# Patch embedding by split float32r passes, streamed first images and packed transposes in an eight-core vision block

## The diff under test

Images 0 to 2 are still multiplied in float32, but each arrives in three parts, and both tiles of an image are multiplied part by part into one PSUM bank. Image 0 is now loaded through ACT's queue beside `w_tok` on SP's. Images 3 to 7 are cut: ACT writes the high part (float32r) of the whole image, DVE the rest, and PE makes three float32r passes for each chunk. `w_tok` is split once, by DVE, into `w_fc2_l`, which serves the second MLP matrix later. A third image buffer is added, which with the split halves lies in memory that other tensors (`hid`, `hid_l`, `oT_a`, the staging area) use later, so the loads of `fc1`, the preparation of `fc2` and the first layer's `oT_a` wait for the last embedding. The two tiles of an image are evicted in one DVE operation. The transposes of the last 64 channels ahead of the output projection go two token tiles at a time (two transposes in place of four), with the copies for them split by partition half and the normalised attention output written in two pieces; the transposes of `oT` take 114 rows in place of 128. The row of the second MLP bias is added in the step `const` instead of `sum`. MERGE, the order of all steps, is new throughout (two lines of eight are shown).

```diff
-IMG_PARTS = 2
+IMG_PARTS = 3
+STREAMED = 3
+BACKS = 4
...
-WORK_SETS, IMG_SLOTS = 3, 2
+WORK_SETS, IMG_SLOTS = 3, 3
 VW = HD + 1
+OW = 3 * 32 + VW + 1
...
@@ -241,7 +263,7 @@
         return 0
     if what in SCORE_STEPS or what == "res" or (what, n, branches(p)) == ("fc2", 0, 1):
         return 2
-    if what in SINGLE_STEPS or (what == "pv" and n % 2 == 0) or what == "fc1":
+    if what in SINGLE_STEPS or (what in ("pv", "tok") and n % 2 == 0) or what == "fc1":
         return 1
     return 0
...
@@ -249,13 +271,14 @@
 def keeps_bank(step):
 
     p, x, what, n = step
-    return x in "ab" and (what == "res" or (what, n, branches(p)) == ("fc2", 0, 1) or (what == "pv" and n % 2 == 0) or (what == "fc1" and branches(p) == 3 and n >= 12))
+    return x in "ab" and (what == "res" or (what, n, branches(p)) == ("fc2", 0, 1) or (what in ("pv", "tok") and n % 2 == 0)
+                         or (what == "fc1" and branches(p) == 3 and n >= 12))
 
 
 def frees_bank(step):
 
     p, x, what, n = step
-    return x in "ab" and (what in ("ot", "out") or (what == "fc1" and branches(p) == 3 and n < 6))
+    return x in "ab" and (what in ("ot", "out") or (what == "tok" and n % 2 == 1) or (what == "fc1" and branches(p) == 3 and n < 6))
 
 
...
+S R Q3 A2 R A4 Q T S2 A E R2 Q A S E2 A2 E2 T A3 S Q2 E T I E R E R A3 I S I E2 I2 T A3 E3 A B A2 B A2 B I B A2 B Q A2 S
+B I M R E B3 E R I A3 E A E2 I S I A M A F T E3 A3 I E F A E2 F2 E2 A R I2 F R E2 M F A3 F3 M A2 I A I M E I A E I2 E2 A
...
@@ -490,7 +518,11 @@
         gum = sb("gum", [128, 3])
         masks = sb("masks", [128, 5, 3])
 
-        img = [sb(f"img_{s}", [128, DC, TI]) for s in range(IMG_SLOTS)]
+        img, img_low, img_high = [], [], []
+        for s in range(2):
+            with nc.sbuf_tensor(f"img_low_{s}", [128, DC, TI], f32r) as low:
+                img_low.append(low)
+            img.append(sb(f"img_{s}", [128, DC, TI]))
...
             task = step[2]
+            if task == "fc1":
+                sp.wait_ge(sem["tok_made"], plan.upto("tok_made", (PAIRS - 1, "a", "tok", 3)))
...
             if task == "tok":
                 wait_loads(v, "tok")
                 nc.vector.tensor_tensor(pos[:, :, :], tok_rows, pos[:, :, :], ALU.add).then_inc(sem["setup_done"], 1)
+            if task == "tok_r":
+
+                for k in range(IMG_PARTS):
+                    v.wait_ge(part_in[0][k], 2 * 16)
+                link(nc.vector.tensor_copy(w_fc2_l[:, 0, :, :], w_tok[:, :, :]))
+                nc.vector.tensor_tensor(w_fc2_l[:, 1, :, :], w_tok[:, :, :], w_fc2_l[:, 0, :, :].bitcast(f32), ALU.subtract)\
+                    .then_inc(sem["setup_done"], 1)
...
@@ -655,6 +703,7 @@
                 nc.vector.tensor_copy(w_mid[64:96, :], w_fc1[96:128, 1, :].bitcast(f32)).then_inc(sem["setup_done"], 1)
             if task == "fc2":
                 wait_loads(v, "fc2")
...
-            if what == "img":
+            if what == "img" and 2 * p + n < STREAMED:
+                b = 2 * p + n
+                for k in range(IMG_PARTS):
+                    part = slice(k * DC // IMG_PARTS, (k + 1) * DC // IMG_PARTS)
+                    if b == 0:
+                        sp.dma_start(w_tok[:, part, :], I["w_tok"][:, part, :]).then_inc(part_in[b][k], 16)
+                    else:
+                        sp.dma_start(img[b][:, part, :], I["x"][b, :, part, :]).then_inc(part_in[b][k], 16)
+                if b == 0:
+                    sp.dma_start(ident[:, :], I["ident"]).then_inc(ident_in, 16)
+            if what == "img" and 2 * p + n >= STREAMED:
                 b = 2 * p + n
 
                 if b >= IMG_SLOTS:
                     q, m = divmod(b - IMG_SLOTS, 2)
                     sp.wait_ge(sem["tok_made"], plan.upto("tok_made", (q, "a", "tok", 2 * m + 1)))
-                for k in range(IMG_PARTS):
-                    part = slice(k * DC // IMG_PARTS, (k + 1) * DC // IMG_PARTS)
-                    if b == 0:
-
-                        sp.dma_start(w_tok[:, part, :], I["w_tok"][:, part, :]).then_inc(first_in[k], 16)
-                    sp.dma_start(img[b % IMG_SLOTS][:, part, :], I["x"][b, :, part, :])\
-                        .then_inc(sem[f"img_in{b % IMG_SLOTS}"] if b else first_in[k], 16)
-                if b == 0:
-                    sp.dma_start(ident[:, :], I["ident"]).then_inc(ident_in, 16)
+                for k in range(2):
+                    part = slice(k * DC // 2, (k + 1) * DC // 2)
+                    sp.dma_start(img[b % IMG_SLOTS][:, part, :], I["x"][b, :, part, :]).then_inc(sem[f"img_in{b % IMG_SLOTS}"], 16)
...
             if what == "tok":
-                u, k = n % 2, (2 * p + n // 2) % IMG_SLOTS
-                if p or n // 2:
-
-                    pe.wait_ge(sem[f"img_in{k}"], plan.upto(f"img_in{k}", (p, "a", "img", n // 2)))
-                for c in range(DC):
-                    if (p, n, c * IMG_PARTS % DC) == (0, 0, 0):
-
-                        pe.wait_ge(first_in[c * IMG_PARTS // DC], 2 * 16)
-                    ins = tile_mm(psum[0:T, t, 0:D], img[k][:, c, u * T:(u + 1) * T], w_tok[:, c, :], c == 0, c == DC - 1)
-                ins.then_inc(sem["tok_made"], 1)
+                u, b = n % 2, image_of(p, n)
+                if b >= STREAMED:
+
+                    pe.wait_ge(sem["cut_made"], plan.upto("cut_made", (p, "a", "cut", n // 2)))
+                    wait_prepared(pe, "tok_r")
+                    split = (img_high[b % 2], img_low[b % IMG_SLOTS])
+                    for c in range(DC):
+                        for j, (a, k) in enumerate(((0, 0), (0, 1), (1, 0))):
+                            ins = nc.tensor.matmul(psum[0:T, t, u * D:(u + 1) * D], split[a][:, c, u * T:(u + 1) * T],
+                                                   w_fc2_l[:, k, c, :], start=u == 0 and c == 0 and j == 0,
+                                                   stop=c == DC - 1 and j == 2, skip_group_check=True)
+                    ins.then_inc(sem["tok_made"], 1)
+                elif u == 0:
+
+                    per = DC // IMG_PARTS
+                    for k in range(IMG_PARTS):
+                        pe.wait_ge(part_in[b][k], 2 * 16 if b == 0 else 16)
+                        for i in range(2):
+                            for c in range(k * per, (k + 1) * per):
+                                ins = nc.tensor.matmul(psum[0:T, t, i * D:(i + 1) * D], img[b][:, c, i * T:(i + 1) * T],
+                                                       w_tok[:, c, :], start=i == 0 and c == 0, stop=c == DC - 1,
+                                                       skip_group_check=True)
+                            if k == IMG_PARTS - 1:
+                                ins.then_inc(sem["tok_made"], 1)
             if what == "xT":
                 if p == 0 and n == 0:
                     pe.wait_ge(ident_in, 16)
 
                 low, high = (0, 128) if n % 2 == 0 else (128, D)
-                for tt in range(4):
+                for tt in range(4 if n != 3 else 2):
+                    if n // 2 == 1:
+                        if n == 3 or tt % 2 == 0:
+                            wait_xn(pe, step, tt if n == 3 else tt // 2)
+                        at = apart(s)[:, (4 * 128 if n == 3 else 0) + tt * 128:(4 * 128 if n == 3 else 0) + (tt + 1) * 128]
+                        ins = nc.tensor.transpose(psum[0:128, t, tt * T:(tt + 1) * T], at, ident[0:T, 0:T])
+                        continue
                     if tt % 2 == 0:
...
                 wait_read(pe, [(p, x, "ot", 2)])
                 for g in range(3):
-                    ins = nc.tensor.transpose(psum[0:T, t, g * 128:(g + 1) * 128], oT[x][:, g, n * T:(n + 1) * T], ident[:, :])
+                    ins = nc.tensor.transpose(psum[0:T, t, g * 128:g * 128 + OW], oT[x][0:OW, g, n * T:(n + 1) * T], ident[0:OW, 0:OW])
...
-            if what == "xT":
+            if what == "img" and (p, n) == (0, 0):
+                for k in range(IMG_PARTS):
+                    part = slice(k * DC // IMG_PARTS, (k + 1) * DC // IMG_PARTS)
+                    act.dma_start(img[0][:, part, :], I["x"][0, :, part, :]).then_inc(part_in[0][k], 16)
+            if what == "cut":
+                b = 2 * p + n
+                act.wait_ge(sem[f"img_in{b % IMG_SLOTS}"], plan.upto(f"img_in{b % IMG_SLOTS}", (p, "a", "img", n)))
+                if b >= STREAMED + 2:
+
+                    act.wait_ge(sem["tok_made"], plan.upto("tok_made", (p - 1, "a", "tok", 2 * n + 1)))
+                nc.scalar.activation(img_high[b % 2][:, :, :], img[b % IMG_SLOTS][:, :, :], ACT.Identity).then_inc(sem["cut_high"], 1)
+            if what == "xT" and n == 3:
+
+                t = wait_full(act, step)
+                for i in range(2):
+                    r = slice(64 * i, 64 * i + 64)
+                    nc.scalar.activation(xT[s][r, 2, :].rearrange("p (j u k) -> p j u k", j=2, u=2)[:, :, i, :],
+                                         psum[r, t, 0:TI].rearrange("p (j k) -> p j k", j=2), ACT.Identity)\
```

(106 more changed lines are left out.)

39 lines of the change are left out of this document (22 added, 17 removed).

## The computation

```python
# patches, class token, position: x (64, 3, 224, 224) -> h (64, 197, 192)
p = patches(x)                                    # (n, 196, 768)
h = concat([cls, p @ W.T + b], 1) + pos_embed
# layer "a": 12 heads of 16, attention weights relu(1 + s + s*s/2), normalised by their sum
h = h + attn_poly(layernorm(h), w_qkv, w_proj, b_proj)
# layer "b": softmax attention; the first 32 images use all heads and channels, the other
# 32 a sum over i of gumbel_weights[i] * branch with 12/(1,2,3) heads and 192/(1,2,3) channels
x = layernorm(h)
x = x + attn_softmax_branches(ln_affine(x))
y = x + mlp_branches(ln_affine(x))                # 192 -> 768, gelu, 768 -> 192, masked likewise
return h + y
```

## Where the time went without the edit

| | |
|---|---|
| median of 3 runs | 280.38 us (279.5 to 295.99) |
| profiled execution: time | 281.87 us |
| profiled execution: span of the slowest core | 280.1 us (cores 274.6 to 280.1) |
| PE busy | 258.5 us, 92% |
| PE weight load busy | 207.8 us, 74% |
| DVE busy | 202.5 us, 72% |
| ACT busy | 185.8 us, 66% |
| POOL busy | 64.3 us, 23% |
| chain that ended last, by engine | PE 46%, issue 19%, DVE 14%, DMA 8%, ACT 7% |

### Its profile

One profiled execution on the slowest core, in us unless ns is written; L12 is line 12 of the kernel. 1 busy time (PEld: TensorE's weight loads), 2 busy tenths in 40 slices (PEclk: granted clock), 3 DMA queues, 4 the chain that ended last, 5 costly groups with the idle time before them and its releaser, 6 DMA issues.

```text
span 280.1 us, 7140 instructions; the slowest of 8 cores (274.6 to 280.1 us)
## 1 busy us (share of the span) xinstructions
PE 258.5 (92%) x2724; PEld 207.8 (74%) x2724; DVE 202.5 (72%) x476; ACT 185.8 (66%) x322; POOL 64.3 (23%) x54
## 2 busy tenths in 40 slices
PE   3698899999999999999999999899789999998894
PEld 2598798787798878677777877687456675867893
DVE  5144832659687799869999789986689677796862
ACT  1003247857866979986789998976597889924530
POOL 8003120112550309100282218001010004205000
PEclk9998999999999999999999999999995999999999
DMA  6447479186048826407500180007300000000021
GB/s 171 140 146 213 115 182 257 48 202 153 2 101 217 220 103 139 127 4 185 163 3 5 30 218 16 4 3 180 83 1 3 30 18 4 4 0 2 0 87 46
DMA packets 10767, 25.40 MB, mean 91 GB/s; under 512 B 3047, under 2 KB 4846, under 8 KB 10734
## 3 DMA queue, kind: packets, MB, share of 16 engines
q1 hardware_dynamic: 10734, 24.94, 33.6%
HBM read 9.02 MB, written 1.22 MB: 37 GB/s over the span
## 4 chain that ended last, share of the span: by engine, by line
PE 46%; issue 19%; DVE 14%; DMA 8%; ACT 7%; SPq 3%; POOL 2%; DVEq 0%; POOLq 0%; ACTq 0%
PE psum L665 37%; DVE neg_max L1208 4%; PE psum L822 4%; DMA img<-in_x 3%; SPq L793 2%; DMA probs<-in_w_in_a 2%; ACT xn L991 2%; PE psum L862 2%; ACT probs L1026 2%; DMA k_st_b<-qk_hi_b 2%; PE psum L926 2%; DVE shift_b L1175 1%; DVE xT L1196 1%; DMA k_st_a<-qk_hi_a 1%; DVE w_in_a L612 1%
## 5 line engine op out<-in xcount | busy, mean ns | idle before, releaser
L1026 ACT ACTIVATE probs<-psum 99x792 f32<-99x792 f32 x96 | 73.7, 830 | 13.5 <-PE psum L665 12.6
L1208 DVE TENSOR_REDUCE neg_max<-psum 99x4 f32<-99x788 f32 x48 | 45.0, 971 | 8.1 <-PE psum L665 7.5
L665 PE MATMUL psum<-w_tok,img 128*99 128x192 f32 x192 | 37.2, 353 | 7.7 <-DMA img<-in_x 7.6
L665 PEld LDWEIGHTS psum<-w_tok,img 128*99 128x99 f32 x192 | 33.4, 181 | 9.4 <-DMA img<-in_x 8.6
L1045 ACT ACTIVATE hid<-psum,bias_fc 128x396 f32<-128x396 f32 x48 | 26.5, 592 | 17.5 <-PE psum L665 12.9
L1073 POOL TENSOR_TENSOR rstd_b<-ve_b,neg_half 99x8 f32<-99x8 f32 (+1 forms) x8 | 11.1, 1394 | 116.0 <-DVE ve_b L1168 116.0
L991 ACT ACTIVATE xn<-h,shift_a,rstd_a 99x192 f32<-99x192 f32 x16 | 7.4, 535 | 21.5 <-DVE shift_a L1175 21.5
L862 PE MATMUL psum<-ident,xn 99*128 99x99 f32 (+1 forms) x160 | 20.2, 262 | 0.9 <-ACT xn L991 0.7
L665 PE MATMUL psum<-probs,vt_b 99*32 99x198 f32 (+1 forms) x384 | 21.0, 351 | 0.0
L1196 DVE TENSOR_TENSOR xT<-psum,xT 128x396 fp32r<-128x396 f32 (+1 forms) x24 | 13.5, 564 | 10.1 <-ACT xT L983 9.8
L665 PE MATMUL psum<-probs,vt_a 99*32 99x198 f32 (+1 forms) x384 | 20.5, 336 | 0.0
(11 more groups left out here) (133 smaller groups left out, 518.8 us busy)
## 6 DMA issues: line engine op xcount, KB each, us to landing
img<-in_x SPq DMA_DIRECT2D x16, 297.0 KB, 4.0
q_st_a<-qk_hi_a SPq DMA_DIRECT2D x16, 148.5 KB, 2.9
k_st_a<-qk_hi_a SPq DMA_DIRECT2D x16, 148.5 KB, 3.0
q_st_b<-qk_hi_b SPq DMA_DIRECT2D x16, 148.5 KB, 2.9
k_st_b<-qk_hi_b SPq DMA_DIRECT2D x16, 148.5 KB, 3.1
q_st_a<-qk_lo_a SPq DMA_DIRECT2D x8, 148.5 KB, 3.0
k_st_a<-qk_lo_a SPq DMA_DIRECT2D x8, 148.5 KB, 2.9
q_st_b<-qk_lo_b SPq DMA_DIRECT2D x8, 148.5 KB, 3.1
```

What stands on the lines that cost most here:

```text
L665: return nc.tensor.matmul(dst, lhs, rhs, start=first, stop=last)
L1026: nc.scalar.activation(probs[0:T, 2 * (w % 2) + n % 2, :, :], psum[0:T, t:t + 2, 0:TP], func, bias=bias)\
L1208: nc.vector.tensor_reduce(dst, src, AX.X, ALU.max, negate=True).then_inc(sem[f"bank_read{t}"], 1)
```

## A guess before measuring

PE was taken to bound the kernel, busy for 258.5 of 280.1 us. Its savings of 9 to 12 us, partly absorbed by added DVE and ACT work, left 8 us: 272.5 us, range 265.5 to 281.

## Timing with the edit

Faster: a run takes 1.1% less time than it did.

The changed kernel takes 277.27 us (median of 11 runs), the kernel before, beside it, 280.09 us: a ratio of 0.9893, 95% interval [0.9858, 0.9928], so about 3 us faster. In a second series on another chip the same comparison gave 0.9924 [0.988, 0.9968]. The forecast was 272.5 us.

A forecast was written before the change was run, and what follows sets the result against it.

The forecast's parts named there:

- The forecast of 8 us: Whole kernel: of 9 to 12 us saved on PE, 8 us left after DVE and ACT partly absorb it.
- Five images save 5 to 7 us: Embedding, images 3 to 7: split float32r products at 3.2 to 3.6 us an image replace float32 at 4.65 us.
- The cuts come early, where DVE has room: Embedding: five cuts add 12 to 14 us on DVE, at most 2.85 us each, early, where it has room.
- The packed transposes drop 16 of 160: 1.4 us: Transposes ahead of the output projections: 16 fewer of 160 on PE, at 85 ns each, save 1.4 us.
- the transposes of 114 rows: Transposes of `oT`: 114 rows in place of 128 save perhaps 0.5 us on PE.
- the added writes on DVE: Attention output: 32 more writes add 3 us on DVE; shorter PE work from 110 to 170 us is partly absorbed.
- Streaming three smaller parts on two queues should start PE earlier: Kernel start: PE starts earlier and stays fed, saving an estimated 2 to 3 us of the 7.6 us wait.
- In the middle PE is busy without a gap, so work taken from it should shorten the span: Middle of the kernel: PE has no gaps, so removing PE work there should shorten the span; no separate size.
- The strongest way to the other side: Early attention and late fc1 load: cuts, splits, shared buffers turn gain into waits, about 284 us; slower was given 0.08.

## Afterwards

### Why the prediction was wrong

The main cause of the measured gain of 3 us is the part of the change that the prediction gave no term: the new order of all steps. From the last transpose of the second layer's attention values (`oT_b`) to the end, PE has nearly the same work left before and after the change (306 to 311 instructions); that stretch took 41.3 to 42.2 us on every core with the old order and 37.9 to 38.5 us on every core of nine profiled executions with the new one, at least 2.8 us and mostly 3.1 us less. 2.3 us of it are a wait of PE for the last hidden halves ahead of the second MLP matrix, which is there on all sixteen profiled cores with the old order and on none of the 72 with the new. The embedding is long done by then; of the change only the order, the place of the bias row and the addresses of some buffers act there, and these were not separated. With the split embedding and the packed transposes both undone, the changed kernel still ran at 0.9884 [0.9837, 0.9931] of the kernel before; complete, it ran at 0.9893 and 0.9924 in two series. Ahead of the last stretch the complete change brought nothing: by the ratio of times the stretch holds the whole gain, and cores with a mean granted clock of 0.997 or more (cores at full clock below) gained 1.7 us in all and 3.1 us in that stretch, so they lost 1.4 us before it. The forecast of 8 us was built from savings ahead of it.

**"Five images save 5 to 7 us."** This term was too large from the start. The float32 price, 4.65 us an image, was PE's busy time over all eight images, some of it in stretches of lower clock; the float32r price, 89 ns a pass, came from the end of the kernel at full clock. The same 12 float32 products (24 records) of one image cost 4.90 us and 4.06 us on one core of the kernel before. PE's timeline, core 6 (start us, us), and under it these two stretches alone (their granted clock is the figure after the busy time):

```profile
24.35 4.90 PE L665 MATMUL psum<-w_tok,img 128*99 128x192 f32 x24
...
33.20 4.06 PE L665 MATMUL psum<-w_tok,img 128*99 128x192 f32 x24
```

```profile
24.35:29.25 4.90, 4.90 (x26) 0.81 0.38 125
33.20:37.26 4.06, 4.06 (x27) 1.00 0.32 69
```

An image's 36 float32r passes took 3.25 us at a granted clock of 1.00 in the changed kernel. This is the chain that ended last, on a core that was not held back:

```profile
32.83 3.25 PE psum L909 x36
```

So the term is 5 x (4.06 - 3.25) = 4.1 us at full clock. The trace of the kernel before held both prices: the 4.06 us, and 36 passes of 89 ns, 3.2 us. Measured over the whole kernel, PE's embedding fell by 3.5 us on one core (36.90 to 33.42) and by 4.5 us on the mean of the eight (37.5 to 33.0), whose clocks differ. A float32 product then costs 4.06 / 12 = 338 ns against 90 ns for a float32r pass, 3.7 times. The Trainium skill, page "FP8 and Floating Point Precision", section TensorE Precision Notes, says that true FP32 makes four passes through the array; the trace is near that rule, and by it, as an estimate, three float32r passes save a quarter. Measured they save 20% (3.25 against 4.06 us). How much of the term reaches the end depends on the packed transposes, as told below: 2.5 us without them, nothing with them.

**"The cuts come early, where DVE has room."** They did come early, and still cost. The cuts were even cheaper in DVE's time than forecast: 1.39 us each where the sum allowed up to 2.85, so 6.9 us and not 12 to 14; DVE's busy time grew by 7.9 us in all where the terms of the forecast make 16 to 18. Yet with float32 products put back and the cuts kept, cores at full clock lost 1.0 us of their lead; with the cuts removed too, they got 1.3 us back. Shrinking three of the five cuts, with every pass kept, gained 0.9 us. An idle share of DVE in an early stretch did not make work there free. Each engine works in the fixed order of steps, so a subtraction of 1.4 us can stand in front of something that PE needs next; this reading was not traced step by step.

**"The packed transposes drop 16 of 160: 1.4 us."** PE's transposes did shrink, from 20.17 to 18.03 us on one core, so the saving was 2.1 us of busy time (and 0.3 us for the transposes of 114 rows, where the forecast had 0.5). But the step from there to the end failed, and with its sign reversed: the packed transposes added alone to the kernel before made it slower, 1.0106 [1.0039, 1.0172], and taken out of the changed kernel they left its cores at full clock at 270.2 us instead of 272.1. The prediction had counted the added writes on DVE and set them aside as partly absorbed. Writing the attention output in one piece again changed nothing (271.9 us), so the second write is not the cause; what is left, the two-part copies and their order against the projection's products, was not isolated.

The two parts also do not add up. In the new order, cores at full clock were faster than those of the kernel before on the same chip by these amounts:

| | without the packed transposes | with them |
|---|---|---|
| float32 products, no cuts | 1.5 us | 1.9 us |
| split embedding | 4.0 us | 1.7 us |

Without the packing the split embedding is worth 2.5 us; with it, nothing. Beside the split the packing costs 2.3 us; without it, nothing. The four values come from three chips and 11 to 27 cores each, but the gap of 4.0 to the other three is well beyond their scatter. Why the two meet badly is open.

**"Streaming three smaller parts on two queues should start PE earlier."** It did not: the first product came at 6.5 to 8.9 us after the change and at 4.5 to 6.4 us before it. Before, PE then waited a second time on most cores, for more of the image; both waits together made 6.2 to 8.0 us, 6.9 on average, and the single one afterwards 7.8 on average. So the forecast saving of 2 to 3 us was a loss of 1 us. The prediction looked at the sizes of the parts and not at the head of the new order, where the class token rows and the position table go onto the queue before `w_tok`. With that alone put back, the first product came at 4.2 to 5.3 us and the kernel ran at 0.9816 [0.9738, 0.9893] of the kernel before. A second queue brought no bandwidth of its own: 204 GB/s in the first 10 us after the change, 196 before it on the same core. The Trainium skill, page "DMA: Bandwidth & Descriptors", section "Issuing engines are not separate DMA queues", says the same: transfers started by different engines run on the same 16 DMA engines and interleave. The trace agrees with it, and the bytes issued ahead of a part are then what delays it.

**"In the middle PE is busy without a gap, so work taken from it should shorten the span."** PE's busy time fell by 7.4 us on one core, its span by 4.6, and part of both was a higher clock (0.987 against 0.975). The 16 transposes put back on PE left its busy time where it was, 250.9 against 250.7 us, and the kernel faster. PE at 92% was not the only limit: the order in which DVE and ACT serve it counted as much.

**The strongest way to the other side** (cuts and shared buffers turn the gain into waits, 284 us) named something that happened in part: the cuts cost about 1 us, not the whole gain and 4 us more.

What stays open: which step of the new order removes the wait in the last stretch, or whether the moved bias row or a buffer's address does, and why the packed transposes cost time beside the split embedding and not without it.

### What to carry to other kernels

Price both sides of an exchange at the same granted clock: a busy time over a group that spans held-back stretches against one from a quiet stretch made 0.8 us an image look like 1.4. When a change comes with a new order of steps, diff the heads of the queues first and give the order a term of its own; here two small transfers moved ahead of the first weights cost 2 us or more, and the order carried the gain. To find where an order gains, compare the time from the same late step to the end in several kernels: here that stretch told old from new order on every core, while whole spans differed by clock. Two parts of a change need not add up: try each alone and both together. The packing took work from the busiest engine, added some to two others and did not pay, though those two were idle part of the time.

### What the runs showed that was not expected

Halving the number of narrow transposes on PE, at the price of more and smaller operations on DVE and ACT, made the kernel before slower by 1.06%. And the granted clock can halve for some microseconds late in the kernel: in the profile of the changed kernel, core 5, the stretch from 180 to 200 us was granted 0.78 on average (0.50, the lower of the two levels, up to 188 us) where core 0 had 1.00. In the three microseconds from 175 us, before the clock fell, PE had been busy for 2.1. This core took 280.4 us where the others took 270.7 to 274.5, and the slowest core sets the time.

```profile
180.00:200.00 20.00, 20.00 (x214) 14.11 (x214) 14.07 (x32) 12.69 (x22) 1.01 (x1) 0.78 0.13 28
```

This is the line of core 5 (busy us and instructions of PE, its weight loads, DVE and ACT are the first four figures after the length). PE is shown busy in all of it and still gets through fewer products than core 0, 214 against 231.
